# Graph attention: the row factor spread through memory instead of TensorE transposes, with a changed prologue and tail

**Profile.** One profiled execution on the slowest core, in us unless ns is written; L12 is line 12 of the kernel. 1 busy time (PEld: TensorE's weight loads), 2 busy tenths in 40 slices (PEclk: granted clock), 3 DMA queues, 4 the chain that ended last, 5 costly groups with the idle time before them and its releaser, 6 DMA issues.

```text
span 169.8 us, 3364 instructions
## 1 busy us (share of the span) xinstructions
PE 154.5 (91%) x1329; PEld 152.4 (90%) x1329; DVE 141.0 (83%) x255; ACT 109.1 (64%) x161; POOL 65.0 (38%) x59
## 2 busy tenths in 40 slices
PE   5965996999999999999999999999999999999820
PEld 5865996999999999999999999999999999898820
DVE  0746689799998999899989998999989448995880
ACT  3183998856974698486876588459749875040560
POOL 2530421404345263608171625435454026134351
PEclk9997899999999999999999999999999999999995
DMA  5999999999993999089935996399604000400421
GB/s 141 335 420 428 369 409 387 404 421 365 413 425 140 321 423 415 41 241 423 419 156 145 388 426 284 88 321 426 282 6 118 4 0 2 124 6 0 139 66 54
DMA packets 21972, 42.33 MB, mean 249 GB/s; under 512 B 1089, under 2 KB 17729, under 8 KB 17985
## 3 DMA queue, kind: packets, MB, share of 16 engines
q1 hardware_dynamic: 21520, 41.95, 66.4%
q10 hardware_dynamic: 432, 0.13, 0.4%
HBM read 37.88 MB, written 4.19 MB: 248 GB/s over the span
## 4 chain that ended last, share of the span: by engine, by line
PE 67%; DVE 14%; DMA 10%; SPq 3%; POOL 2%; issue 2%; POOLq 0%; DVEq 0%
PE acc L635 53%; DMA xs<-in_x 10%; DVE weights L455 7%; PE prep L612 6%; PE g_row L630 4%; PE prep L601 3%; SPq L182 1%; POOL res L251 1%; DVE y L531 1%; DVE num L527 1%; DVE ey L537 1%; DVE rden L529 1%; DVE stats L419 1%; DVE num L464 1%; PE prep L616 1%
## 5 line engine op out<-in xcount | busy, mean ns | idle before, releaser
L635 PE MATMUL acc<-v,weights 128*128 128x129 f32 x1024 | 119.1, 275 | 1.4 <-DVE num L527 1.0
L635 PEld LDWEIGHTS acc<-v,weights 128*128 128x128 f32 x1024 | 116.8, 192 | 1.8 <-DVE num L527 1.2
L455 DVE SCALAR_TENSOR_TENSOR weights<-g_row,q_col,edges 128x1024 f32<-128x1024 f32 x64 | 79.2, 1275 | 6.4 <-PE g_row L630 6.4
L327 ACT ACTIVATE edges<-adj_cols 128x2048 bf16<-128x2048 int32 x31 | 58.8, 1908 | 24.5 <-DVE weights L455 24.5
L239 POOL TENSOR_TENSOR v<-wh,b_col 128x1032 f32<-128x1032 f32 (+2 forms) x9 | 15.5, 1723 | 36.4 <-ACT b_col L321 36.4
L429 DVE TENSOR_SCALAR xn<-xs,stats,rstd 128x128 f32<-128x128 f32 x64 | 24.3, 442 | 2.5 <-POOL rstd L234 2.5
L251 POOL TENSOR_TENSOR res<-ey,xs 128x1024 f32<-128x1024 f32 x7 | 16.5, 2360 | 12.8 <-DVE ey L474 12.8
L231 POOL TENSOR_SCALAR var<-stats 128x8 f32<-128x8 f32 (+1 forms) x9 | 1.8, 202 | 38.5 <-DVE stats L419 38.5
L419 DVE BATCH_NORM_STATS2 stats<-xs 128x6 f32<-128x256 f32 x32 | 11.3, 416 | 6.0 <-DMA xs<-in_x 6.0
L245 POOL TENSOR_TENSOR y<-num,rden 128x1024 f32<-128x1024 f32 x7 | 13.3, 1898 | 7.0 <-DVE rden L470 7.0
L612 PE MATMUL prep<-u,hT 128*128 128x130 f32 x128 | 15.8, 276 | 0.1
(11 more groups left out here) (46 smaller groups left out, 72.2 us busy)
## 6 DMA issues: line engine op xcount, KB each, us to landing
adj_cols<-in_adj_turned SPq DMA_DIRECT2D x31, 1024.0 KB, 11.4
xs<-in_x SPq DMA_DIRECT2D x7, 512.0 KB, 7.2
out<-res SPq DMA_DIRECT2D x7, 512.0 KB, 3.6
adj_cols<-in_adj_turned SPq DMA_DIRECT2D x2, 512.0 KB, 7.1
xs<-in_x SPq DMA_DIRECT2D x2, 256.0 KB, 3.8
out<-xn SPq DMA_DIRECT2D x8, 64.0 KB, 1.7
w_rows<-in_w ACTq DMA_DIRECT2D x1, 64.0 KB, 2.6
u<-in_w_turned ACTq DMA_DIRECT2D x1, 64.0 KB, 6.1
```

The lines of the kernel that those rows point to most:

```text
L327: nc.scalar.activation(edges[:, 2 * c:2 * c + 2], adj_cols[:, slot], ACT.Relu, scale=LARGE).then_inc(edges_ready, 1)
L455: nc.vector.scalar_tensor_tensor(weights[:, jt], g_row[:, :], q_col[:, n % 2, jt:jt + 1], edges[:, jt], ALU.max, ALU.min).then_inc(weighte ...
L635: return nc.tensor.matmul(bank_of(i), weights[:, jt, i * P:(i + 1) * P], v[:, n % 2, jt], start=jt == 0 and i % 3 == 0, stop=jt == TILES - ...
```

**Timings so far.**

| what | value |
| --- | --- |
| time, median of 3 runs | 170.7 us |
| the profiled execution's own time | 171.6 us |
| its span | 169.8 us |
| busy: TensorE, VectorE, ScalarE, GpSimd | 154.5, 141.0, 109.1, 65.0 us |
| product matmuls (line 635), share of the chain that ended last | 53% |
| transposes of the row factor (line 630), busy | 9.2 us in 64 instructions |
| VectorE waiting for the row factor, all eight batches | 6.4 us |
| first edge weights of the first batch start | 18.27 us |
| VectorE waiting in the tail for the last residual | 2.1 us |

**Task.**

```python
h = jnp.maximum(_layernorm(x, axis=-1), 0.0)
Wh = jnp.einsum('bni,oi->bno', h, W)
si = Wh @ a1
sj = Wh @ a2
e = jax.nn.leaky_relu(si[:, :, None] + sj[:, None, :], negative_slope=0.2)
attention = jax.nn.softmax(jnp.where(adj > 0, e, NEG_INF), axis=-1)
h_prime = jnp.einsum('bij,bjo->bio', attention, Wh)
x = x + jax.nn.elu(h_prime)
```

**Patch.** After the first batch the row factor no longer goes through TensorE. SyncE writes the 1,024 factors (tile g_col) to a scratch row in memory, reads that row back into all 128 partitions (tile g_wide), and ScalarE copies it, reordered, into the same place in PSUM. The two transfers stand in SyncE's order between the second and the third edge load of the batch three ahead. The first batch still uses the transposes. The projection of batch 1 moves into the loop. The variance moves from GpSimd to VectorE (as 128 times the variance, with the square root of 128 applied later by ScalarE), the first batch's drains and maxima are reordered, the last batch's results are kept in another tile, so that VectorE no longer waits there for GpSimd's residual, and x and the output are laid out so that a partition's eight rows are contiguous in memory.

```diff
+        g_wide = sb("g_wide", [P, P * TILES])
...
+        last, last_e = xn, hT
...
-                sp.dma_start(tiles(xs[:, n]), x_t[n]).then_inc(x_loaded[n], 16)
+                sp.dma_start(tiles(xs[:, n]), x[n]).then_inc(x_loaded[n], 16)
...
+            def spread_factor(n):
+                sp.wait_ge(factors_ready, n + 1)
+                sp.dma_start(g_rows[n].rearrange("o (p t) -> (o p) t", t=TILES), g_col[:, :]).then_inc(g_written, 16)
+                sp.wait_ge(g_written, 16 * n)
+                wait(sp, g_filled, n)
+                sp.dma_start(g_wide[:, :], g_rows[n].to_broadcast([P, N])).then_inc(g_spread, 16)
...
+            for c in range(CHUNKS):
+                load_adj(2, c)
             for n in range(BATCHES):
                 if n + 3 < BATCHES:
                     load_x(n + 3)
-                if n + 2 < BATCHES:
-                    for c in range(CHUNKS):
-                        load_adj(n + 2, c)
+                    load_adj(n + 3, 0)
+                    load_adj(n + 3, 1)
+                if n < LAST:
+                    spread_factor(n + 1)
+                if n + 3 < BATCHES:
+                    load_adj(n + 3, 2)
+                    load_adj(n + 3, 3)
                 if n > 0:
                     store(n - 1)
...
-            def reciprocal_deviation(n, t0, t1, count):
-                pool.wait_ge(stats_ready, count)
-                nc.gpsimd.tensor_scalar(var[:, t0:t1], stats[:, n % 2, t0:t1, 2], 1.0 / D, EPS, ALU.mult, ALU.add
-                                        ).then_inc(var_ready, 1)
+            def reciprocal_deviation(t0, t1, count):
...
-                if t1 == TILES:
-                    o = (t1 - t0) * UW + 2
-                    wait(act, num_copied, len(BANKS) * (n - 1))
-                    done = nc.scalar.activation(tiny_row[:, n % 2, 0:D], bank[:, o:o + D], ACT.Copy, scale=TINY)
-                done.then_inc(drained, 1)
+                done.then_inc(drained if t1 < TILES else wh_ready, 1)
+
+            def drain_sum(n):
+                t0, t1 = WH_FILLS[-1]
+                o = (t1 - t0) * UW + 2
+                wait(act, num_copied, len(BANKS) * (n - 1))
+                nc.scalar.activation(tiny_row[:, n % 2, 0:D], prep[(1 + len(WH_FILLS)) % 3][:, o:o + D], ACT.Copy, scale=TINY
+                                     ).then_inc(drained, 1)
+
+            def fill_g(n):
+                act.wait_ge(g_spread, 16 * n)
+                act.wait_ge(weighted, TILES * n)
+                nc.scalar.activation(g_row[:, :].rearrange("q (t p) -> q t p", p=P),
+                                     g_wide[:, :].rearrange("q (p t) -> q t p", t=TILES), ACT.Copy).then_inc(g_filled, 1)
 
             def exp_factors(n):
-                act.wait_ge(drained, DRAINS * (n + 1))
+                act.wait_ge(wh_ready, n + 1)
+                wait(act, g_written, 16 * (n - 1))
...
+            drain_hT(0, 0)
             act.wait_ge(adj_head_loaded, 16)
             nc.scalar.activation(edges[:, 0], adj_cols[:, 0, 0], ACT.Relu, scale=LARGE).then_inc(head_marked, 1)
-            prepare(0)
-            for i in range(len(WH_FILLS)):
-                drain_wh(0, i)
+            drain_hT(0, 1)
+            drain_wh(0, 0)
+            widen_hsum(0)
+            drain_wh(0, 1)
+            drain_wh(0, 2)
             exp_factors(0)
-            prepare(1)
...
                     mark_edges(n + 1, 2)
+                    fill_g(n + 1)
                     mark_edges(n + 1, 3)
...
+            def scaled_variance(n, t0, t1, count):
+                dve.wait_ge(stats_ready, count)
+                nc.vector.tensor_scalar(var[:, t0:t1], stats[:, n % 2, t0:t1, 2], D * EPS, None, ALU.add
+                                        ).then_inc(var_ready, 1)
+
...
             dve.wait_ge(y_ready, LAST)
-            dve.wait_ge(res_ready, LAST)
...
-            fill_hT(1, 0)
-            fill_hT(1, 1)
             fill_m(0)
-            fill_g(0)
-            for i in range(len(WH_FILLS)):
-                fill_wh(1, i)
+            fill_g()
             for n in range(LAST):
-                if n > 0:
-                    fill_hT(n + 1, 0)
-                    fill_hT(n + 1, 1)
+                fill_hT(n + 1, 0)
+                fill_hT(n + 1, 1)
                 sum_source(n, 0)
                 sum_source(n, 1)
-                if n > 0:
-                    for i in range(len(WH_FILLS)):
-                        fill_wh(n + 1, i)
+                for i in range(len(WH_FILLS)):
+                    fill_wh(n + 1, i)
                 sum_source(n, 2)
                 sum_source(n, 3)
                 fill_m(n + 1)
                 sum_source(n, 4)
                 sum_source(n, 5)
-                fill_g(n + 1)
                 finish_tiles(n)
...
+    rows = np.asarray(x).reshape(batches, nodes // 128, 128, -1).transpose(0, 2, 1, 3)
...
+    args.append(nc.dram_tensor("g_rows", (batches, 1, nodes), FP32, kind="Internal").ap())
```

More of the change, by code:

```diff
@@ L1 @@
+import math
 import concourse.bass as bass
@@ L10, with graph_attention_kernel @@
 AX = mybir.AxisListType
[L13 to L16, removed]
+def graph_attention_kernel(nc, x, adj, adj_turned, w, w_turned, a, g_rows, out):
+    BATCHES, P, TILES, D = x.shape
+    N = TILES * P
     HT = TILES // 2
@@ L29, in graph_attention_kernel @@
     NO_EDGE = -9e15
+    ROOT_D = math.sqrt(D)
     WH_FILLS = ((0, 3), (3, 6), (6, 8))
@@ L38, in graph_attention_kernel @@
     LAST_ORDER = (0, 3, 6, 1, 4, 7, 2, 5)
-    x_t = x.rearrange("b (t p) d -> b p t d", p=P)
-    out_t = out.rearrange("b (t p) d -> b p t d", p=P)
     adj_t = adj.rearrange("b (t p) j -> b p t j", p=P)
@@ L101, in graph_attention_kernel @@
         prep_filled, drained, hsum_ready = sem("prep_filled"), sem("drained"), sem("hsum_ready")
-        m_filled = sem("m_filled")
+        m_filled, wh_ready = sem("m_filled"), sem("wh_ready")
         sjmax_ready, m_ready = sem("sjmax_ready"), sem("m_ready")
@@ L105, in graph_attention_kernel @@
         g_filled, v_ready = sem("g_filled"), sem("v_ready")
+        g_written, g_spread = sem("g_written"), sem("g_spread")
         head_marked, adj_head_loaded = sem("head_marked"), sem("adj_head_loaded")
@@ L139, in graph_attention_kernel @@
         gen_rows = wh[:, 0]
-        last = xn
+        last, last_e = xn, hT
         CHAIN = 5
@@ L182, in load_adj @@
                 sp.dma_start(adj_cols[:, slot], adj_turned[n, :, 2 * c:2 * c + 2]).then_inc(adj_loaded[slot], 16)
+            def spread_factor(n):
[4 more added lines that the diff above has]
+                sp.dma_start(g_wide[:, :], g_rows[n].to_broadcast([P, N])).then_inc(g_spread, 16)
             def store(n):
                 sp.wait_ge(res_ready, n + 1)
-                sp.dma_start(out_t[n], tiles(res[:, :])).then_inc(stored, 16)
-            sp.dma_start(tiles(xs[:, 0, 0:HN]), x_t[0, :, 0:HT]).then_inc(x_head_loaded, 16)
-            sp.dma_start(tiles(xs[:, 0, HN:N]), x_t[0, :, HT:TILES]).then_inc(x_loaded[0], 16)
+                sp.dma_start(out[n], tiles(res[:, :])).then_inc(stored, 16)
+            sp.dma_start(tiles(xs[:, 0, 0:HN]), x[0, :, 0:HT]).then_inc(x_head_loaded, 16)
+            sp.dma_start(tiles(xs[:, 0, HN:N]), x[0, :, HT:TILES]).then_inc(x_loaded[0], 16)
             sp.dma_start(adj_cols[:, 0, 0:1], adj_turned[0, :, 0:1]).then_inc(adj_head_loaded, 16)
@@ L209, in _ @@
                 sp.wait_ge(last_res, k + 1)
-                sp.dma_start(out_t[LAST, :, i], last[:, cols]).then_inc(last_stored[i], 16)
+                sp.dma_start(out[LAST, :, i], last[:, cols]).then_inc(last_stored[i], 16)
             def general_tile(n, r, t):
@@ L215, in general_tile @@
                 sp.wait_ge(gen_res_ready, r + 1)
-                sp.dma_start(out_t[bass.ds(n, 1), :, t:t + 1, :].rearrange("o p t d -> p (o t d)"), gen_res
+                sp.dma_start(out[bass.ds(n, 1), :, t:t + 1, :].rearrange("o p t d -> p (o t d)"), gen_res
                              ).then_inc(gen_stored, 16)
@@ L261, in _ @@
             pool.wait_ge(consts_ready, CONSTANTS)
-            reciprocal_deviation(0, 0, HT, 1)
-            reciprocal_deviation(0, HT, TILES, 2)
-            reciprocal_deviation(1, 0, TILES, 3)
+            reciprocal_deviation(0, HT, 1)
+            reciprocal_deviation(HT, TILES, 2)
+            reciprocal_deviation(0, TILES, 3)
             scale_rows(0, 0, 2)
@@ L268, in _ @@
                 if n + 2 < BATCHES:
-                    reciprocal_deviation(n + 2, 0, TILES, n + 4)
+                    reciprocal_deviation(0, TILES, n + 4)
                 if n > 0:
@@ L278, in _ @@
                 pool.wait_ge(last_elu, k + 1)
-                nc.gpsimd.tensor_tensor(last[:, cols], ey[:, cols], x_of(LAST, i, i + 1), ALU.add).then_inc(last_res, 1)
+                nc.gpsimd.tensor_tensor(last[:, cols], last_e[:, cols], x_of(LAST, i, i + 1), ALU.add).then_inc(last_res, 1)
             def general_batch(n):
@@ L290, in drain_hT @@
```

(55 more changed lines are left out.)

**Outcome.** Slower: a run takes 21.8% more time than it did.

The changed kernel takes 208.9 us (median of 4 runs, 206.4 to 209.9) against 170.7 us (170.2 to 171.6): the ratio is 1.218, with a 95% interval of 1.206 to 1.231. The profiled execution took 209.9 us, its span is 208.1 us. The medians are over all runs of a kernel, while the ratios leave out slow ones, over 1.5% above its fastest, of which the profiled execution of the changed kernel is one.

The account below looks back on a forecast made before the run. TensorE was taken to set the pace, with VectorE close behind. From 170.7 us, plus 15 for the stall, minus 2 for the tail, plus 0.5, gave about 184; expected 183.5 us, between 175 and 189.

Parts of the forecast that it names:

- The stall ahead of batch 1: Before batch 1: its row factor queues behind 16.8 MB of loads, ScalarE's copy ending near 49 us; about 15 us lost.
- The later batches: Loop after batch 1: factors at 11.3 us, about 6 for two transfers, 1.2 for the copy; 18.5 us a batch.
- Later the queue is shorter: Later batches' transfers: fewer loads ahead of them than at batch 1, two transfers taking about 6 us, though the loop is tight.
- The prologue: Start of the kernel: x in longer rows, variance on VectorE, earlier maximum gain 1.5 to 3 us, swallowed by the stall.
- The tail: End of the kernel: no longer waiting for GpSimd's residual gains about 2 us.
- The side forecast (slower): Whole kernel: chance 0.85 slower, 0.11 faster, 0.04 within 0.5%.
- The ceiling put on the gain, 0.6 us a batch: Steady loop: VectorE alone needs about 17.5 us, so at most 0.6 us a batch, some 3.5 in all, returns.

**Why the prediction was wrong.**

The main cause is the row factor's way through memory. With the transposes on TensorE kept and all the rest of the change in place the kernel took 174.6 us, so this way costs 34.3 us of the 38.2 that the change loses. What it waits for most is the small write, 4 KB, among the edge loads in flight: it took 12.0, 2.5, 7.3, 4.8 and 4.1 us in the batches with loads, landing each time 0.2 to 0.5 us after the load issued just ahead of it, and 1.4 us in the last two, without. Issued ahead of the loads of the batch three ahead it took 6.7 us and then 1.4 to 1.7, and the kernel 189.6 us; with the edges of batch 2 moved behind it too, it took 1.4 us the first time. Given to ScalarE's queue instead of SyncE's it still took 7.0 us the first time and 3.9 to 4.9 in the batches after, and the kernel 205.1 us: loads on one queue hold up a write on the other. With the same loads in flight, some 5 of the first write's 12.0 us thus go with its place in SyncE's queue and the rest does not; that is one pair of traces.

In spans, the loss is 38.3 us (169.8 to 208.1), and its parts are read from the first edge weights of the batches:

- The stall ahead of batch 1, 15 us forecast: 14.5 us measured (52.48 against 37.97 us with the transposes kept). The forecast had the write land near 45 us, the broadcast near 48 and the copy end near 49; it was 46.2, 50.4 and 52.5. This step held, and so did its reason: the write landed at 46.2 us, 0.2 us after the last load issued ahead of it. That 14.5 meets 15 so well is in part luck: counted as the forecast counted it, from the 33.7 us of the kernel before, the stall is 18.8 us, and it holds the prologue's loss.
- The later batches, forecast to need 11.3 us to the factors, 6 for the two transfers and 1.2 for the copy, 18.5 us in all, "near the old period": they lie 21.6 us apart in the mean, 20.5 us more over six periods (129.5 against 109.0), where the forecast's sum had 0.5 (by its own 18.5 us it should have had 2.0). **This is the step that failed.** The two transfers, from the issue of the write on, took 7.4 us in the mean (4.7 to 11.8), the copy 2.05, and the factors came after 11.7: over six periods 8.3, 5.1 and 2.7 us beyond the forecast, and 2.3 for waits between them.

  "Later the queue is shorter" did not hold where it mattered. The edge load ahead of each of these writes waits until ScalarE has read the second of a batch's four pieces of edges, and soon after that ScalarE makes the factors of the same batch; so the load is issued only 1.4 to 3.0 us before the write, and the write lands 0.2 to 0.5 us after it. SyncE's stop at the write is not the reason: on ScalarE's queue, without that stop, the last load still went out 1.4 to 2.4 us before each write.

  With the write ahead of these loads the six periods were 15.3 us shorter. The 5.2 us that are left fit ScalarE's copy, put at 1.2 us and measured at 2.06, since it reads with a stride of 32 bytes; without the reordering it took 1.03. That part shows even where no load is left: in the last two batches the transfers are done in time, the copy waits until VectorE has read the old row, VectorE waits 1.0 us for the copy, and no batch is shorter than 18.4 us.
- The prologue, forecast to gain 1.5 to 3 us (and to lose that again in the stall): it lost 4.3 us, since batch 1 starts at 37.97 instead of 33.68 us with the transposes kept. The first edge weights start no earlier than before (18.8 against 18.27 us, 18.29 with the transposes kept): the product with a, first in TensorE's order, waits for its 1 KB load until 8.8 us, where it started at 4.6 us before. Issuing that load 0.5 us earlier brought the first weights to 15.4 us and 1.9 us of time back. Batch 0 is then still 18.1 us long, where it was 15.4; that this is the projection of batch 1, moved into it, fits but was not tried by itself.
- The tail, forecast to gain 2 us: 1.0 us measured (26.15 against 27.14 us from the last batch's first weights to the end; 0.2 to 0.9 in the other kernels with the new tail). The wait did go, but part of it came back inside an instruction, as the timelines show (start, duration, engine, line), first before the change, then after:

```profile
157.48 0.29 DVE L527 TENSOR_TENSOR num<-acc,tiny_row 128x129 f32<-128x129 f32 x1 [2.13 <-POOL res L251]
...
158.01 0.29 DVE L531 TENSOR_SCALAR y<-num,rden 128x128 f32<-128x128 f32 x1
```

```profile
194.26 2.35 POOL L263 TENSOR_TENSOR res<-ey,xs 128x1024 f32<-128x1024 f32 x1 [5.16 <-DVE ey L510]
...
194.50 0.29 DVE L566 TENSOR_TENSOR num<-acc,tiny_row 128x129 f32<-128x129 f32 x1
...
195.02 1.68 DVE L570 TENSOR_SCALAR y<-num,rden 128x128 f32<-128x128 f32 x1
```

VectorE starts its first average 2.3 us sooner (12.55 instead of 14.82 us after the batch's first weights), but the scaling behind it takes 1.68 us instead of 0.29 and ends at 196.7, just after GpSimd's addition at 196.6. The Trainium skill (SBUF — State Buffer, Who interferes with whom) says that VectorE in a mode with two ports and GpSimd exclude each other for a whole instruction; the trace fits, with the 1.68 us beside it, though it does not show VectorE's mode.

The side forecast (slower) was right. The ceiling put on the gain, 0.6 us a batch, fits too: with both transfers on ScalarE's queue and the copy without reordering, the first period whose write met no load came down to 17.7 us (132.09 to 149.76), VectorE waiting 0.3 us for the row ahead of the batch that follows, close to the 17.5 us that its work was put at. So some 0.5 us a batch was there to win from 18.16, against a way through memory that takes 1.4 + 3.3 + 2.06 us at its best.

**What to carry to other kernels.**

A transfer on the path of dependences is priced by what is in flight when it is issued, not by its size: 4 KB took 1.4 us alone and 12.0 us behind the loads of the next two batches, and another issuing engine freed it only in part (7.0 us). Before moving work off a full engine, look at how full the next one is; VectorE at 17.3 of 18 us left 0.5 us a batch to gain. Look too at what sets a prefetch free: here the step that lets a large load go out runs 1.4 to 3.0 us before the small transfer is ready, so the load is always just ahead of it; with the small transfer first in the order, the kernel took 189.6 us instead of 208.9.

**What the runs showed of the hardware.**

TensorE's clock followed the stall. The stretches of the changed kernel for TensorE alone (length, busy, granted clock, DMA share, GB/s):

```profile
40.00:54.00 14.00, 0.45 (x5) 0.67 0.61 229
55.00:62.00 7.00, 6.42 (x29) 0.51 0.95 367
62.00:72.00 10.00, 10.00 (x92) 1.00 0.55 177
```

After 14 us with 0.45 us of work TensorE went on at 0.51 of full speed, the lower of its two levels (1.2 GHz), from 55 to 62 us: sixteen products took 6.97 us there, and 3.74 at full clock. The factors of batch 2 came 12.9 us after batch 1's first weights, those of batch 3 11.3 us after batch 2's, so the stall of 16.8 us had about 1.6 us more behind it; that the clock is the whole reason was not shown by itself.

A 4 KB write landed 0.2 to 0.5 us after the 1 MB load issued just ahead of it, in the five batches of the changed kernel with loads, and 1.4 us after its issue with none in flight.

A pass of ScalarE over 1,024 fp32 values from SBUF into PSUM took 1.03 us in order and 2.06 us with a stride of 32 bytes on its input. Issued 0.5 us later, a load of 1 KB among larger ones was there 2.9 us later.
